# VectorE computes the whole last wavelength's exponential in 20 of 32 attention units, with its products in the next unit

## What was changed

In the 20 units that have no expert and come after unit 3, VectorE computes all four chunks, and ScalarE has 15 steps. In units 2 and 3, where ScalarE did the whole last wavelength, VectorE computes two chunks and ScalarE the other two in one instruction. The 8 units with an expert keep three chunks. VectorE's and ScalarE's parts go to one tile, `shared`. Where VectorE does all, TensorE multiplies the last wavelength in step 0 of the next unit, after that unit's first batch; in the last unit it comes ahead of the batch of wavelength 14. The copy, the turn and the sum of the last group move by one step, the heads too. VectorE's operations are dealt to the steps anew.

```diff
-            D_UNITS = [u for u in range(UNITS) if KINDS[u // 2] not in (FIRST, SECOND)]
-            D_OPS_AT = (2, 1, 2, 0, 2, 2, 1, 2, 0, 2, 2, 0, 3, 2, 0, 0)
+            D_CHUNKS = [{FIRST: 0, SECOND: 2, PLAIN: 4, EXPERT: 3, FINAL: 4}[KINDS[u // 2]] for u in range(UNITS)]
...
+            D_OPS_AT = {0: (0,) * W,
+                        2: (0, 0, 2, 1, 0, 0, 2, 2, 0, 0, 2, 1, 1, 1, 2, 0),
+                        3: (2, 1, 2, 0, 2, 2, 1, 2, 0, 2, 2, 0, 3, 2, 0, 0),
+                        4: (1, 1, 2, 0, 1, 3, 2, 1, 2, 1, 3, 2, 2, 3, 3, 1)}
+            D_OPS_LAST = (2, 2, 2, 2, 2, 3, 2, 2, 2, 2, 2, 2, 2, 1, 0, 0)
...
-            COPY_AT = {last + 1: q for q, last in enumerate(LAST_OF)}
-            TURN_AT = {last + 2: q for q, last in enumerate(LAST_OF)}
-            SUM_AT = {7: 0, 9: 1, 11: 2, 14: 3, 17: 4, 18: 5}
-            HEADS_AT = 3
+            COPY_AT = {3: 0, 6: 1, 8: 2, 11: 3, 14: 4, 17: 5}
+            TURN_AT = {4: 0, 7: 1, 9: 2, 12: 3, 15: 4, 18: 5}
+            SUM_AT = {7: 0, 9: 1, 11: 2, 14: 3, 17: 4, 19: 5}
+            HEADS_AT = 4
...
                     def step(phase, w, k, rr):
-                        pe_products(pe, u, par, w)
+                        if D_CHUNKS[u] < ALL_CHUNKS or w < W - 2:
+                            pe_products(pe, u, par, w)
+                        elif u == UNITS - 1:
+                            pe_products(pe, u, par, 2 * W - 3 - w)
+                        elif w == W - 2:
+                            pe_products(pe, u, par, w)
+                        if w == 0 and u and D_CHUNKS[u - 1] == ALL_CHUNKS:
+                            pe_products(pe, u - 1, 1 - par, W - 1)
...
+            def all_products_done(eng, u):
+
+                eng.wait_ge(pv_done, 2 + EXPS_BEFORE[u + 1])
+                if D_CHUNKS[u] == ALL_CHUNKS:
+                    eng.wait_ge(whole_done, WHOLE_BEFORE[u] + 1)
+
+            def shared_free(eng, u):
+
+                sharing = [v for v in range(u) if D_CHUNKS[v]]
+                if sharing:
+                    all_products_done(eng, sharing[-1])
...
                 if op == 0:
                     if c == 0:
                         dve.wait_ge(sc_read, scores_read(u))
-                        if u != D_UNITS[0]:
-                            dve.wait_ge(pv_done, 2 + W * (D_UNITS[D_UNITS.index(u) - 1] + 1))
+                        shared_free(dve, u)
...
             def act_step(act, u, w, par):
 
-                if w == W - 1 and u in D_UNITS:
-                    act.wait_ge(pv_done, 2 + u * W)
-                    blocks = T[par][:, :].rearrange("p (j b) -> p j b", j=GR)[:, :, DCHUNKS * SEQ:]
-                    nc.scalar.activation(Pr_short[:, :, :], blocks, ACT.Exp, bias=LN_FACTOR if DCHUNKS % QT else 0.0, scale=scales[u % 2][w]).then_inc(exp_done, 1)
+                if w == W - 1 and D_CHUNKS[u] == ALL_CHUNKS:
                     return
+                if w == W - 1 and D_CHUNKS[u]:
+                    c = D_CHUNKS[u]
+                    shared_free(act, u)
...
```

More of the change, by code:

```diff
@@ L72, in attention_and_experts @@
     DCOLS = 4 * SEQ
-    DCHUNKS = 3
-    SHORT = (COLS // DCOLS - DCHUNKS) * SEQ
+    ALL_CHUNKS = COLS // DCOLS
     DOPS = 7
@@ L141, in attention_and_experts @@
         pv_s = [sb(f"pv_s{i}", [P, BANK]) for i in range(2)]
-        Pr_short = sb("Pr_short", [P, GR, SHORT])
         d_scaled = sb("d_scaled", [P, DCOLS], i32)
         d_mantissa = sb("d_mantissa", [P, DCOLS])
-        d_out = [sb(f"d_out{i}", [P, DCOLS]) for i in range(DCHUNKS)]
+        shared = sb("shared", [P, ALL_CHUNKS, DCOLS])
         rsum = sb("rsum", [P, SLOTS, OTW])
@@ L512, in attention_and_experts @@
                 "inverted", "gain_ready", "terms_ready", "terms_summed", "summed"))
-            exp_table, t0_copied, d_step = asem("exp_table"), asem("t0_copied"), asem("d_step")
+            exp_table, t0_copied, d_step, whole_done = asem("exp_table"), asem("t0_copied"), asem("d_step"), asem("whole_done")
             x_made, x_read = asem("x_made"), asem("x_read")
@@ L901, in pe_products @@
                 slot, bank = w - FIRST_OF[q], pv_bank[q % 2]
-                opens, closes = slot == 0, w == LAST_OF[q]
-                shared = w == W - 1 and u in D_UNITS
+                shares = w == W - 1 and D_CHUNKS[u] > 0
+                by_vector = D_CHUNKS[u] if shares else 0
+                before_last = by_vector == ALL_CHUNKS and u == UNITS - 1
+                opens = w == FIRST_OF[q] if u < UNITS - 1 or w < W - 2 else before_last
+                closes = w == LAST_OF[q] if u < UNITS - 1 or w < W - 2 else not before_last
                 pe.wait_ge(v_staged, u + 1)
-                if not shared:
-                    pe.wait_ge(exp_done, u * W + w + 1)
+                if not shares:
+                    pe.wait_ge(exp_done, EXPS_BEFORE[u] + w + 1)
                 if opens:
@@ L911, in pe_products @@
                         c = half * QT + kt
[L912 to L915, removed]
+                        if shares and c < by_vector:
+                            pe.wait_ge(d_step, DOPS * (CHUNKS_BEFORE[u] + c + 1))
+                        if shares and c == by_vector:
+                            pe.wait_ge(exp_done, EXPS_BEFORE[u] + w + 1)
                         for j in range(GR):
@@ L918, in pe_products @@
                             at = LEAD + blk * VC - slot * OC
[L919 to L922, removed]
+                            if shares:
+                                moving = shared[:, c, j * SEQ:(j + 1) * SEQ]
                             else:
-                                moving = Pr_short[:, j, (c - DCHUNKS) * SEQ:(c - DCHUNKS + 1) * SEQ]
+                                moving = Pr[(LONG_BEFORE[u] + w) % RING][:, blk * SEQ:(blk + 1) * SEQ]
                             ins = nc.tensor.matmul(bank[VC * j:VC * (j + 1), half * SEQ:(half + 1) * SEQ], Vst[par][:, at:at + VC],
@@ L927, in pe_products @@
                                                    stop=closes and half == 1 and kt == QT - 1)
-                ins.then_inc(pv_done, 1)
+                ins.then_inc(whole_done if by_vector == ALL_CHUNKS else pv_done, 1)
+            def all_products_done(eng, u):
[6 more added lines that the diff above has]
+                    all_products_done(eng, sharing[-1])
             def dve_d_exp(dve, u, par, i):
                 c, op = divmod(i, DOPS)
-                made = DOPS * (D_UNITS.index(u) * DCHUNKS + c)
+                made = DOPS * (CHUNKS_BEFORE[u] + c)
                 r1, s1, r2, s2 = QUAD
                 half, kt = divmod(c, QT)
-                out_ = d_out[c]
+                out_ = shared[:, c, :]
                 if op == 0:
@@ L952, in dve_d_exp @@
                     dve.wait_ge(d_step, made + 2)
-                    ins = nc.vector.scalar_tensor_tensor(out_[:, :], d_mantissa[:, :], r1, d_mantissa[:, :], ALU.add, ALU.mult)
+                    ins = nc.vector.scalar_tensor_tensor(out_, d_mantissa[:, :], r1, d_mantissa[:, :], ALU.add, ALU.mult)
                 elif op == 4:
@@ L957, in dve_d_exp @@
                     dve.wait_ge(d_step, made + 4)
-                    ins = nc.vector.scalar_tensor_tensor(out_[:, :], out_[:, :], s1, d_scaled[:, :].bitcast(f32), ALU.add, ALU.mult)
+                    ins = nc.vector.scalar_tensor_tensor(out_, out_, s1, d_scaled[:, :].bitcast(f32), ALU.add, ALU.mult)
                 else:
                     dve.wait_ge(d_step, made + 6)
-                    ins = nc.vector.scalar_tensor_tensor(out_[:, :], d_mantissa[:, :], s2, out_[:, :], ALU.add, ALU.mult)
+                    ins = nc.vector.scalar_tensor_tensor(out_, d_mantissa[:, :], s2, out_, ALU.add, ALU.mult)
                 ins.then_inc(d_step, 1)
             def dve_products(dve, u, q):
-                dve.wait_ge(pv_done, u * W + LAST_OF[q] + 1 + 2)
+                if q == GROUPS - 1:
+                    all_products_done(dve, u)
+                else:
+                    dve.wait_ge(pv_done, EXPS_BEFORE[u] + LAST_OF[q] + 1 + 2)
                 dve.wait_ge(turned, u * GROUPS + q + 1)
@@ L1017, in act_step @@
             def act_step(act, u, w, par):
-                if w == W - 1 and u in D_UNITS:
-                    act.wait_ge(pv_done, 2 + u * W)
-                    blocks = T[par][:, :].rearrange("p (j b) -> p j b", j=GR)[:, :, DCHUNKS * SEQ:]
-                    nc.scalar.activation(Pr_short[:, :, :], blocks, ACT.Exp, bias=LN_FACTOR if DCHUNKS % QT else 0.0, scale=scales[u % 2][w]).then_inc(exp_done, 1)
+                if w == W - 1 and D_CHUNKS[u] == ALL_CHUNKS:
                     return
[L1024 to L1027, removed]
+                if w == W - 1 and D_CHUNKS[u]:
+                    c = D_CHUNKS[u]
+                    shared_free(act, u)
+                    blocks = T[par][:, :].rearrange("p (j b k) -> p j b k", j=GR, k=SEQ)[:, :, c:, :]
+                    nc.scalar.activation(shared[:, c:, :].rearrange("p c (j k) -> p j c k", k=SEQ), blocks, ACT.Exp,
```

(31 more changed lines are left out.)

## The computation

```python
def wl_step(acc, wl):
    cpm, iw = wl
    m = cpm[None, :, None, None]
    scores = jnp.einsum('bhqd,bhkd->bhqk', Q * m, K * m) * SCALE
    scores = scores * jnp.cos(KERR * scores * scores)
    attn = jax.nn.softmax(scores, axis=-1)
    out = jnp.einsum('bhqk,bhkd->bhqd', attn, V)
    return (acc + out * iw, None)
acc, _ = jax.lax.scan(wl_step, acc0, (cos_pm, interference_weights))
x = x + attention(xn) + experts(xn)
```

## The kernel as it stood

| what | value |
|---|---|
| median of 3 runs | 1819.21 us (1818.4 to 1819.35) |
| profiled execution: its time, its span | 1817.41 us, 1815.7 us |
| ScalarE busy | 1748.2 us, 96% |
| TensorE matmul busy | 1487.7 us, 82% |
| VectorE busy | 1365.8 us, 75% |
| 1000 to 1557 us: ScalarE, VectorE, TensorE busy | 557.00, 437.78, 439.00 us |
| 560 to 785 us (units with an expert): the same | 223.93, 191.42, 215.11 us of 225 |

### Profiler output for the unedited kernel

How to read it: one execution, slowest core, us unless ns; L and a number is a source line. 1 busy time by engine, 2 the same in 40 slices (tenths; PEclk the granted TensorE clock), 3 DMA queues, 4 the chain that set the end, 5 groups by cost and what they waited for, 6 DMA issues and landing times. The chain is left out here.

```text
span 1815.7 us, 45541 instructions
## 1 busy us (share of the span) xinstructions
PE 1487.7 (82%) x20014; PEld 936.6 (52%) x20014; DVE 1365.8 (75%) x2386; ACT 1748.2 (96%) x553; POOL 151.5 (8%) x168
## 2 busy tenths in 40 slices
PE   3797887877789999999997787787777787778776
PEld 2364554544456666656664454454444455444544
DVE  8545666777888888988887788787787777778764
ACT  3699999999999999999999999999999999999995
POOL 6200111110000000000000033232000000000000
PEclk9799999999999999999999999999999999999999
DMA  6000111000011110011000000000000000000001
GB/s 208 19 15 15 38 53 37 25 24 15 28 30 42 42 42 31 26 31 42 22 22 15 19 13 23 25 24 18 15 13 4 15 15 15 15 15 2 8 13 31
DMA packets 44998, 50.06 MB, mean 28 GB/s; under 512 B 6725, under 2 KB 37359, under 8 KB 44799
## 3 DMA queue, kind: packets, MB, share of 16 engines
q1 hardware_dynamic: 42463, 42.91, 7.4%
q0 software_dynamic: 2048, 4.20, 0.8%
q10 hardware_dynamic: 288, 0.00, 0.0%
HBM read 30.96 MB, written 15.73 MB: 26 GB/s over the span
## 5 line engine op out<-in xcount | busy, mean ns | idle before, releaser
L1027 ACT ACTIVATE Pr<-T 128x4096 f32<-128x4096 f32 x484 | 1702.5, 3623 | 5.5 <-PE bank L925 4.7
L925 PE MATMUL bank<-Pr,Vst 128*32 128x256 f32 x15488 | 939.9, 382 | 278.6 <-ACT Pr L1027 162.4
L925 PEld LDWEIGHTS bank<-Pr,Vst 128*32 128x32 f32 x15488 | 524.9, 110 | 578.7 <-issue 376.7
L868 DVE COPY T<-bank 128x512 f32<-128x512 f32 x252 | 173.4, 688 | 162.7 <-PE bank L862 162.7
L984 DVE RECIPROCAL rsum<-bank 128x48 f32<-128x48 f32 (+1 forms) x192 | 80.3, 418 | 165.4 <-PE bank L975 164.1
L852 DVE TENSOR_REDUCE negmax<-bank 128x2 f32<-128x512 f32 x256 | 164.6, 684 | 34.9 <-PE bank L846 34.4
L1002 PE MATMUL bank_b<-terms,ident 128*128 128x128 f32 x1024 | 148.3, 277 | 0.5 <-DVE terms L990 0.5
L1002 PEld LDWEIGHTS bank_b<-terms,ident 128*128 128x128 f32 x1024 | 129.9, 191 | 11.9 <-issue 9.5
L968 DVE COPY pv_s<-bank 128x512 f32<-128x512 f32 x192 | 130.6, 680 | 0.3 <-PE bank L925 0.3
L975 PE MATMUL bank<-ident,pv_s 128*128 128x128 f32 x768 | 118.7, 277 | 2.0 <-DVE pv_s L968 2.0
L958 DVE SCALAR_TENSOR_TENSOR d_out<-d_out,d_scaled 128x1024 f32<-128x1024 f32 x84 | 109.2, 1300 | 0.0
(11 more groups left out here) (177 smaller groups left out, 878.7 us busy)
## 6 DMA issues: line engine op xcount, KB each, us to landing
Ks<-qk_parts SPq DMA_DIRECT2D x31, 288.0 KB
Qs<-qk_parts SPq DMA_DIRECT2D x93, 96.0 KB
work<-in_L_ffn_w_dram SPq DMA_DIRECT2D x16, 256.0 KB, 3.5
qk_parts<-Pr SPq DMA_DIRECT2D x8, 384.0 KB, 2.7
qk_parts<-work SPq DMA_DIRECT2D x8, 384.0 KB, 2.8
dispatched<-T SPq DMA_DIRECT2D x5, 512.0 KB, 5.4
region<-dispatched SPq DMA_DIRECT2D x8, 320.0 KB, 3.5
expert_out<-work SPq DMA_DIRECT2D x8, 320.0 KB, 2.4
```

Of the source, the lines that this page charges most:

```text
L868: nc.vector.tensor_copy(T[par][:, ds(p * BANK, BANK)], sc_bank[rr][:, :]).then_inc(sc_read, 1)
L925: ins = nc.tensor.matmul(bank[VC * j:VC * (j + 1), half * SEQ:(half + 1) * SEQ], Vst[par][:, at:at + VC], moving, start=opens and half == ...
L1027: nc.scalar.activation(Pr[n % 2][:, :], T[par][:, :], ACT.Exp, scale=scales[u % 2][w]).then_inc(exp_done, 1)
```

## Expected

ScalarE was taken to bound the kernel. Savings of 19 us in 20 units, 3.4 us in units 2 and 3 and about 1 us at the end made 23 to 24 us; less 2 us for stalls, 1797.5 us, between 1793.5 and 1807.

## Measured

Change in run time: -0.47%.

The changed kernel took 1810.26 us (median of 6 runs, 1809.65 to 1811.66) against 1819.15 us (6 runs), a ratio of 0.9953 (95% interval 0.994 to 0.9966). It is faster by 8.9 us; 21.7 us were forecast, and the time lies above the range. The profiled execution took 1809.65 us with a span of 1807.9 us. In the rows POOL is GpSimd and SPq the queue in which SyncE issues transfers.

The account below looks back on a forecast made before the run.

Parts of the forecast that it names:

- ScalarE bounds the kernel; 0.95 us go in each of 20 units: ScalarE's exponentials run back to back; taking the short one out of 20 units saves 0.95 us each, 19 us.
- Everything saved lies on the path: Whole kernel: the savings, together 23 to 24 us, all shorten the kernel's time.
- the 3.4 us of units 2 and 3: Units 2 and 3: half of a long exponential goes, saving 1.7 us each, 3.4 us.
- VectorE's chunk costs 7.0 us and some 4 us are spare: One chunk more brings VectorE to 49.2 of a 52.8 us unit, 93%; some 4 us spare before the next batch closes.
- I take off 2 us for short stalls: Whole kernel: an allowance of 2 us for short stalls, subtracted from the summed saving.
- About 1 us at the end from the new order of the last two batches: Last unit: wavelength 15 goes ahead of 14, leaving one batch after the last exponential, not two; saves about 1 us.
- The strongest way to the other side: VectorE's loop sets all 20 units at 55 us: VectorE's waits for TensorE stay near 6 us; 20 units each 1.3 us slower, 1845 us; slower overall given 0.04.

## Afterwards

### Why the prediction was wrong

The forecast was 1797.5 us, between 1793.5 and 1807; the kernel took 1810.26 us. The direction was right, the size was not, by 13 us. The main cause: the change took 22.4 us of ScalarE's work away, and 13.2 us of that came back as ScalarE waited for TensorE in six of the 32 units. Of these, 7.6 us lie in units 19 to 22, where VectorE's operations had stood still beside GpSimd's, and 5.6 us in units 3 and 4, where TensorE waited for loads queued behind a store.

- *ScalarE bounds the kernel; 0.95 us go in each of 20 units.* Right. In the 15 units with four chunks and no disturbance the length fell by 0.90 to 0.97 us, in most of them from 53.56 to 52.62 us.
- *Everything saved lies on the path.* Wrong for the 3.4 us of units 2 and 3, where VectorE took two of four chunks. There the turn to the next unit is set by a chain that ScalarE is not part of: VectorE's last part of the projection, its store, and the loads for unit 5 or 6 that SyncE issues behind the store. A shorter unit only waits longer for it, and in unit 2 an operation of VectorE's chunk stood ahead of the cast that the store waits for, which came 1.1 us later. ScalarE stood 3.73 us in unit 3, and 4.30 us in unit 4 where it had stood 2.51. With the loads ahead of the store, and nothing else altered, both stalls went and the kernel took 1800.57 us; with units 2 and 3 put back to ScalarE it took 1807.18 us, less than with the change. The stall of 2.51 us in the trace of before was a sign that could have been read: here, shortening a step ahead of a wait for a load gained nothing.
- *VectorE's chunk costs 7.0 us and some 4 us are spare.* The spare was about right: where VectorE lost 6.1 us, ScalarE stood 1.57 to 1.72 us, so some 4.4 us were absorbed. The cost was not the same in all units, as GpSimd was left out of it. In units 18 to 21 GpSimd adds the experts' output, 7.5 us of operations that read SBUF. The new order of VectorE's work puts two operations with two SBUF inputs beside them, and they took 5.14 and 3.40 us in place of 1.22 each; in the old order one was met, and took 2.97 us. ScalarE then stood in each following unit. With GpSimd's operations left out the kernel took 1802.34 us, and with the same work in four pieces 1802.71 us.
- *I take off 2 us for short stalls.* This is the term of the sum that was mis-sized: it measured 13.2 us, 7.6 in units 19 to 22 and 5.6 in units 3 and 4. It was judged from one quiet turn and an average over 557 us. A sign already lay in that average: one VectorE operation with two SBUF inputs had a mean of 1443 ns there, where its like took 1.22 us.
- *About 1 us at the end from the new order of the last two batches.* The gain is there, but the measured pair hides it. The last group's division came 0.8 us sooner after the exponential, yet from the last exponential to the end it was 23.1 us before and 23.4 us after. In the middle of this tail the granted clock was 0.50, where it had been 0.80. With the loads ahead of the store it was 0.76 there, and the tail took 22.2 us, 0.9 less than before; the old kernel with its loads moved, at 0.50, took 24.0 us. Why the clock of the tail differs between runs stays open.
- *The strongest way to the other side: VectorE's loop sets all 20 units at 55 us.* Four of them came close to that length, at 54.4 to 54.6 us, and only through GpSimd.

With both causes removed the changed kernel took 1792.56 us, and the old one with the loads moved in the same way 1816.41 us. Of the 23.9 us between them, 22.2 us lie in the traces between the first exponential and the end of the last, where 22.4 us of work were removed, so nothing else of size is missing there.

### What to carry to other kernels

Before an engine with slack is given more work, look at that work in every stage, not at a mean: what else runs beside it there (GpSimd, here, in 4 of 32 units), and which chain ends last at the end of the shortened step. A shorter step ahead of a wait for a transfer gained nothing here until the transfer was issued sooner, and a load that stands behind an unrelated store in one list can be moved ahead of it. Where a rare long operation blocks a busy engine, cutting it into pieces may do: here it was worth as much as leaving it out.

### What the runs showed of the hardware

- GpSimd's and VectorE's operations shut one another out. With GpSimd's 128x1024 operations running, VectorE's with two SBUF inputs took 5.14 and 3.40 us in place of 1.22; a copy from PSUM beside a 128x256 piece of GpSimd's kept its 0.68 us. The Trainium skill, page "SBUF — State Buffer", section "Who interferes with whom", says that a VectorE instruction with two SBUF inputs contends with a GpSimd instruction that reads SBUF, and that the one that is first keeps the port pair for its whole instruction; the trace agrees on the lock, as VectorE's ended 1.1 us after GpSimd's, which is about one operation's time. On the order it differs: GpSimd's second operation began at 1129.92 and still went ahead of VectorE's, which stood from 1127.77.
- It goes both ways: GpSimd's third operation took 3.26 us with VectorE's operation finishing ahead of it, 2.38 us in the kernel before, and four pieces of its first took 5.88 us where the whole had taken 2.37.
- A GpSimd operation can go ahead of a VectorE one that already waits: the 5.14 us spanned the rest of one GpSimd operation and the whole of the next, in each of the four units.
- A one-input integer operation of VectorE beside GpSimd's pieces took 1.10 us in place of 0.69. The same section of the Trainium skill lists `tensor_scalar` among the operations that can take the shared pair in a two-port mode; this row agrees.
- A wait of TensorE of 2.98 us in a stretch where it was busy half the time was followed by some 4 us at a mean granted clock of 0.57, so that a batch took 3.54 us in place of 1.93. After a wait of 1.27 us at the same turn of the kernel before, the batch took 1.94 us.
